# Graph attention on one core: the projection of each group moved behind its second score, copied out by VectorE, and a third early head in every fourth group

**Profiler page.** One profiled execution on the slowest core, in us unless ns is written; L12 is line 12 of the kernel. 1 busy time (PEld: TensorE's weight loads), 2 busy tenths in 40 slices (PEclk: granted clock), 3 DMA queues, 4 the chain that ended last, 5 costly groups with the idle time before them and its releaser, 6 DMA issues.

```text
span 1150.2 us, 48053 instructions
## 1 busy us (share of the span) xinstructions
PE 1119.3 (97%) x20608; PEld 873.3 (76%) x20608; DVE 875.3 (76%) x1610; ACT 871.3 (76%) x1121; POOL 1010.7 (88%) x1160
## 2 busy tenths in 40 slices
PE   5799999999999999999999999999999999999997
PEld 3578787777878777777877878778787787877876
DVE  5687777877788777887778777788778877777783
ACT  2687877878787887778778787787877778778783
POOL 3699988999789988899888998889988999888896
PEclk9799999999999999999999999999999999999999
DMA  7641514514143242333333232331414415135101
GB/s 229 183 109 32 125 29 114 137 40 112 36 125 103 48 103 76 93 94 76 76 96 100 67 92 59 120 95 48 112 48 112 114 38 123 28 81 135 40 3 56
DMA packets 70353, 100.88 MB, mean 88 GB/s; under 512 B 10496, under 2 KB 36352, under 8 KB 70144
## 3 DMA queue, kind: packets, MB, share of 16 engines
q1 hardware_dynamic: 70144, 97.82, 32.4%
HBM read 22.28 MB, written 8.39 MB: 27 GB/s over the span
## 4 chain that ended last, share of the span: by engine, by line
PE 89%; POOL 5%; SPq 2%; DMA 1%; DVE 1%; issue 1%; ACT 0%; DVEq 0%; ACTq 0%
PE scores L352 25%; PE work L367 22%; PE work L390 18%; PE work L308 10%; PE work L316 5%; PE work L328 5%; PE work L382 3%; POOL pair_sum L669 2%; SPq L206 2%; POOL ring L661 1%; POOL quad_sum L672 1%; PE work L301 1%; DMA k<-split 1%; POOL key_sum L675 1%; DMA bk_sb<-in_L_gnn_bk_dram 0%
## 5 line engine op out<-in xcount | busy, mean ns | idle before, releaser
L517 DVE CUSTOM_DVE_ANT_0 ring<-scores,mask 128x1024 f32<-128x1024 f32 x512 | 601.7, 1218 | 119.1 <-PE scores L352 117.9
L616 ACT COPY probs_t<-work 128x1024 f32<-128x1024 f32 x256 | 260.4, 1017 | 179.9 <-PE work L367 179.9
L367 PEld LDWEIGHTS work<-ident,ring 64*128 64x128 f32 x8192 | 327.0, 139 | 81.0 <-issue 28.6
L352 PE MATMUL scores<-k,q 64*128 64x512 f32 x2048 | 372.5, 441 | 9.9 <-DMA k<-ring 9.2
L661 POOL TENSOR_SCALAR ring<-ring,rowmin 128x1024 f32<-128x1024 f32 x256 | 288.3, 1126 | 77.4 <-DVE rowmin L517 77.1
L367 PE MATMUL work<-ident,ring 64*128 64x64 f32 x8192 | 344.5, 224 | 2.6 <-DVE split L484 1.8
L669 POOL TENSOR_TENSOR pair_sum<-probs_t 128x512 f32<-128x512 f32 x256 | 329.2, 1286 | 0.0
L606 ACT ACTIVATE ring<-ring,rowmin 128x1024 f32<-128x1024 f32 x256 | 291.4, 1140 | 14.3 <-DVE rowmin L517 14.3
L618 ACT ACTIVATE probs_t<-work 128x1024 f32<-128x1024 f32 x256 | 262.8, 1027 | 23.5 <-PE work L367 23.2
L390 PE MATMUL work<-probs_t,v 128*32 128x128 f32 x8192 | 248.9, 274 | 0.0
L390 PEld LDWEIGHTS work<-probs_t,v 128*32 128x32 f32 x8192 | 228.2, 111 | 0.0
(11 more groups left out here) (41 smaller groups left out, 657.1 us busy)
## 6 DMA issues: line engine op xcount, KB each, us to landing
q<-split SPq DMA_DIRECT2D x248, 128.0 KB, 2.7
k<-split SPq DMA_DIRECT2D x240, 128.0 KB, 2.8
xh<-in_x_dram SPq DMA_DIRECT2D x32, 256.0 KB, 4.3
res<-in_x_dram SPq DMA_DIRECT2D x32, 256.0 KB, 3.0
out_dram<-res SPq DMA_DIRECT2D x32, 256.0 KB, 2.2
mask<-in_adj_dram SPq DMA_DIRECT2D x8, 512.0 KB, 6.5
k<-ring SPq DMA_DIRECT2D x16, 128.0 KB, 2.8
q<-ring SPq DMA_DIRECT2D x8, 128.0 KB, 2.7
```

The lines of the kernel that those rows point to most:

```text
L352: mm = pe.matmul(scores[u % 2][:, r * QH:(r + 1) * QH], q4[half][rows, j, qt * P:(qt + 1) * P], k4[g][rows, j, part, :], start=(part == 0) ...
L367: mm = pe.transpose(banks[:, r, t * QP:(t + 1) * QP], ring[rows, u % RING, t * P:(t + 1) * P], ident[rows, rows])
L517: dve.tensor_tensor_reduce(ring[:, slot, :], scores[u % 2][:, :], mask[:, half * QT + qt, :], 1.0, 3.4e38, ALU.add, ALU.min, rowmin[:, slo ...
L616: act.copy(dst, work[WORK_OF[j]][:, :, :]).then_inc(block_taken, 1)
```

**Timings so far.**

| | us |
|---|---|
| median of three runs (1149.87 to 1151.5) | 1150.78 |
| the profiled execution | 1152.24 |
| its span, first to last instruction | 1150.2 |
| TensorE matmuls busy | 1119.3 (97%) |
| TensorE weight loads busy | 873.3 (76%) |
| VectorE busy | 875.3 (76%) |
| ScalarE busy | 871.3 (76%) |
| GpSimd busy | 1010.7 (88%) |

**Reference program.**

```
h = max(layernorm(x), 0)
q, k, v = h @ Wq + bq, h @ Wk + bk, h @ Wv + bv        # 8 heads of 32
s = q k^T / sqrt(32) + (1 - adj) * -1e9                # 1024 x 1024 per head
out = softmax(s) v
y = x + (out @ Wo + bo)
```

**Change tried.**

- **TensorE**: the projection comes after the second score of a group. The third and fourth scores then follow each other between the third and the fourth block of transposes. The fourth block waits until the projection is copied out. Head 2 now goes to `work[1]` and head 3 to `work[0]`.
- **VectorE** copies the projection out behind its second mask: v and o as before, h with its relu, and q and k with their bias into a new SBUF tile `full`. After `scale_attention` it subtracts the high half (`low_part`).
- **ScalarE** rounds the high half from `full` instead of PSUM (`high_part`), and loses the relu of h. Its early exponentials come between the blocks.
- **Head 3 is early as well in groups 3, 7, 11 and 15 of a batch.**
- The layer norm's steps come in pairs, behind the second mask. At the start VectorE waits for Wq only after all four quarters are normalised.
- The last batch has one output product more in its group 13 and one less after the end; after the last group `attend` makes the attention first and the sums second.

```
-    EARLY = (0, 2)
-    LATE = (1, 3)
+    def early(n):
+        return (0, 2, 3) if n % QT == QT - 1 else (0, 2)
...
+    LAST = PREP[:13] + [[("o", (0, 0), 0)], [("o", (0, 1), 0)], [("o", (1, 0), 0)]]
+    AFTER = ("o", (1, 1))
...
-    NORM = [(5, 6, 7, 9), (10, 11, 13, 14), (17, 18, 19, 21), (22, 23, 25, 26)]
+    NORM = [(1, 2), (3, 4), (5, 6), (6, 7)]
...
-        WORK_OF = (0, 1, 0, 1)
+        WORK_OF = (0, 1, 1, 0)
...
                 store_y(b, 0, 0)
+                if last:
+                    load_res(b, 1, 0)
                 store_y(b, 0, 1)
...
                     wait_for(pe, block_taken, U * b + u + 1)
+                    for what, arg, off in prep_of(n, first, last):
+                        prep_product(b + off, what, arg, h_bank if what == "h" else product_bank)
+
+                    wait_for(pe, block_taken, U * b + u + 2)
                     transposes(b, u + 2)
                     score_ahead(u + AHEAD + 2)
-                    wait_for(pe, block_taken, U * b + u + 2)
+                    score_ahead(u + AHEAD + 3)
+
+                    for what, arg, off in prep_of(n, first, last):
+                        prep_banks_free(b + off, what, arg)
                     transposes(b, u + 3)
-                    score_ahead(u + AHEAD + 3)
 
                     wait_for(pe, block_taken, U * b + u + 3)
...
+            attend(B - 1, GROUPS - 1, last_attention_bank)
+            add_sums(B - 1, GROUPS - 1, last_sums_bank)
...
+                    wait_for(dve, product["qk"], nth(b, what, arg))
+
+                    wait_for(dve, split_ready, nth(b, what, arg) - 1)
+                    dve.tensor_scalar(full[:, :], bank, (bq_sb if what == "q" else bk_sb)[:, g:g + 1], None,
+                                      ALU.add).then_inc(full_ready, 1)
...
+            def low_part(b, what, arg):
+
+                if what in "qk":
+                    wait_for(dve, hi_ready, nth(b, what, arg))
+                    parts_of = split_for(b, what, arg)
+                    dve.tensor_tensor(parts_of[:, 1, :], full[:, :], parts_of[:, 0, :].bitcast(F32),
+                                      ALU.subtract).then_inc(split_ready, 1)
...
+                    take_block(b, u)
+                    take_block(b, u + 1)
+                    exponential_ahead(n + 1, 0)
+                    take_block(b, u + 2)
+                    exponential_ahead(n + 1, 2)
+                    take_block(b, u + 3)
                     for what, arg, off in prep_of(n, first, last):
-                        prep_out(b + off, what, arg, h_bank if what == "h" else product_bank)
-                    exponential_ahead(u + HG + EARLY[1])
+                        high_part(b + off, what, arg)
+                    exponential_ahead(n + 1, 3)
```

More of the change, by code:

```diff
@@ L38, in graph_attention, with late, early_count, late_count @@
     REP = 2 * HG * DMA
-    EARLY = (0, 2)
-    LATE = (1, 3)
+    def early(n):
+        return (0, 2, 3) if n % QT == QT - 1 else (0, 2)
+    def late(n):
+        return tuple(j for j in range(HG) if j not in early(n))
+    EARLY_BEFORE = [sum(len(early(m)) for m in range(n)) for n in range(GROUPS + 1)]
+    def early_count(b, n, j):
+        return EARLY_BEFORE[GROUPS] * b + EARLY_BEFORE[n] + sum(i < j for i in early(n))
+    def late_count(b, n, j):
+        return HG * (GROUPS * b + n) + j - early_count(b, n, j)
     PREP = [[("q", 1, 0)], [("o", (1, 0), -1)], [("k", (1, 0), 0)], [("k", (1, 1), 0)],
[2 rows of a table removed]
[2 rows of a table added]
             [("v", (0, 0), 1)], [("v", (0, 1), 1)], [("o", (0, 0), 0)], [("o", (0, 1), 0)]]
-    AFTER = [("o", (1, 0)), ("o", (1, 1))]
+    LAST = PREP[:13] + [[("o", (0, 0), 0)], [("o", (0, 1), 0)], [("o", (1, 0), 0)]]
+    AFTER = ("o", (1, 1))
     FIRST = [("h", 0), ("h", 1), ("k", (0, 0)), ("h", 2), ("h", 3), ("q", 0), ("k", (0, 1)),
@@ L72, in prep_of @@
     def prep_of(n, first, last):
-        return [(w, a, off) for w, a, off in PREP[n]
+        return [(w, a, off) for w, a, off in (LAST if last else PREP)[n]
                 if not (first and (off < 0 or off == 0 and (w, a) in FIRST) or last and off > 0)]
@@ L95, in graph_attention @@
         split = [sb(f"split_{i}", [P, 2, QH], F32R) for i in range(2)]
+        full = sb("full", [P, QH])
         v_sb = [sb(f"v_{g}", [P, TILES, P]) for g in range(G)]
@@ L181, in spreads, with nth_full @@
             return REP * (4 * b + (count + i) // 2 - (len(FIRST_SPLIT) + i) // 2)
+        def nth_full(b, what, arg):
+            return nth(b, what, arg) - len(FIRST_SPLIT)
         def normalise_x(eng, b, q):
@@ L220, in load_x, with load_res @@
                 sp.dma_start(xh[:, q, :, :], quarter_view(x, b, q)).then_inc(x_loaded[q], DMA)
[L222 to L226, removed]
+            def load_res(b, half, p):
+                wait_for(sp, y_stored[p], DMA * (2 * b + half))
+                sp.dma_start(res[:, p, :, :], quarter_view(x, b, 2 * half + p)).then_inc(res_loaded[p], DMA)
             def store_y(b, half, p):
@@ L273, in batch @@
                     store_y(b - 1, 1, 1)
-                load_res(b, 0)
+                for p in range(2):
+                    load_res(b, 0, p)
                 spread(b, "q", 3)
@@ L280, in batch @@
                 store_y(b, 0, 0)
+                if last:
+                    load_res(b, 1, 0)
                 store_y(b, 0, 1)
-                load_res(b, 1)
+                if not last:
+                    load_res(b, 1, 0)
+                load_res(b, 1, 1)
             for b in range(B):
@@ L370, in transposes, with add_sums, attend @@
                             mm.then_inc(block_ready, 1)
-            def attend(b, n):
+            def add_sums(b, n, bank):
+                wait_for(pe, sums_added, late_count(b, n, HG))
+                wait_for(pe, exp_ready, early_count(b, n, HG))
+                for j in range(HG):
+                    if j in early(n):
+                        slot = (HG * n + j) % SUMS
+                        mm = pe.matmul(bank[j * HD:(j + 1) * HD, :], rowsum[:, slot:slot + 1].broadcast_to([P, HD]),
+                                       ident[:, :], start=True, stop=True)
+                    else:
+                        mm = pe.matmul(bank[j * HD:(j + 1) * HD, :], ones[:, :], key_sum[:, n % 2, j // 2, :, :],
+                                       start=True, stop=True)
+                mm.then_inc(summed, 1)
+            def attend(b, n, bank):
                 g = n // (GROUPS // G)
@@ L376, in attend @@
                 wait_for(pe, v_ready, nth(b, "v", (g, 1)))
[L377 to L387, removed]
                 for t in range(TILES):
                     for j in range(HG):
-                        mm = pe.matmul(work[1][j * HD:(j + 1) * HD, 0, 0:P], v_sb[g][:, t, j * HD:(j + 1) * HD],
+                        mm = pe.matmul(bank[j * HD:(j + 1) * HD, :], v_sb[g][:, t, j * HD:(j + 1) * HD],
                                        probs_t[:, n % 2 * HG + j, :, t, :], start=(t == 0), stop=(t == TILES - 1))
@@ L544, in _ @@
             for n, (what, arg) in enumerate(FIRST):
-                prep_out(0, what, arg, first_banks[n % len(first_banks)])
+                first_out(what, arg, first_banks[n % len(first_banks)])
             for u in range(AHEAD):
@@ L728, in batch @@
                         bias_res(b, 0, n - 8)
+                    if last and n >= GROUPS - 2:
+                        bias_res(b, 1, n - GROUPS + 2)
             for b in range(B):
                 batch(b, b == 0, b == B - 1)
-            for p in range(2):
-                bias_res(B - 1, 1, p)
 _INS = ["x", "adj", "L0_gnn_Wq", "L0_gnn_bq", "L0_gnn_Wk", "L0_gnn_bk", "L0_gnn_Wv", "L0_gnn_bv", "L0_gnn_Wo", "L0_gnn_bo"]
```

186 lines of the change are left out of this document (100 added, 86 removed), and 4 rows, old and new, of the table PREP.

**Effect.** Faster: a run takes 2.2% less time than it did.

The changed kernel takes **1124.9 us** (median of 4 runs, 1123.71 to 1126.13) against 1150.32 for the kernel before on the same chip: a ratio of 0.9778, 95% interval [0.9761, 0.9795], 2.2% faster. The forecast was 1135.7, so the time lies inside the range of 1117 to 1154, but the gain is 25.4 us where 15 were priced. It is just outside the forecast's own 1125 to 1146 and nearer to the faster rival's 1116.8 than to 1135.7; the pieces of a group tell which of the two mechanisms it was. The profiled execution took 1126.13 us, its span 1124.3.

What follows compares the result with a forecast made beforehand. TensorE's own sequence was taken to bound the kernel; -16.5 (new order) + 5.3 (late projections) - 0.8 (start) - 3.1 (end) = -15.1 us gave 1135.7 us, with its own range 1125 to 1146 and an overall range 1117 to 1154.

Steps and rivals of the forecast that it cites:

- the faster rival: On TensorE, third transposes (T2) pay nothing behind the projection: -34 us, 1116.8 us; chance 0.15.
- What bounds the kernel, and the waits removed: TensorE's sequence sets the time; third and fourth scores (S7, S8) stop waiting for VectorE's masks: -0.30 us a group.
- T2 at +0.16, A at nothing: On TensorE, third transposes behind the projection cost +0.16 us; sums (A) behind the fourth transposes cost 0, at most 0.16.
- The slower rival: Projection to T2 and T3 to sums each cost a change of shape: 1154.6 us, 1166.4 with dearer S8; chance 0.18.
- The ScalarE rival: ScalarE replaces VectorE as the wait: T0 waits 0.06 us, 15 projections about 0.5 more; about 1150 us; chance 0.10.
- S8 behind S7 at no saving: On TensorE, the fourth score directly behind the third still costs 0.52 us: change 0, upper bound 0.10.
- The late projections, +5.3 us: Behind a third early exponential on ScalarE, block 0 ends late and the projection starts 0.35 us late, 15 times.
- The third early head "worth nothing while GpSimd has room": Work that the third early exponential takes off GpSimd gains nothing, GpSimd being busy 125.70 us of a batch.
- T3 waiting for VectorE: Fourth transposes wait for VectorE's copy-out if relu and layer norm steps together exceed 1.44 us; a sign of being wrong.
- Start and end: Start: no wait for the fourth Wq quarter, -0.8 us; end: attention first, one product moved, -3.1 us.

Runs made afterwards that it cites:

- (1): The changed kernel with the projection back behind the fourth score, copy-out behind the fourth mask, third early head kept: 1162.28 us, 1.0094 to the kernel before.
- (7): The changed kernel with the third score first behind the projection, then third transposes, fourth score, fourth transposes: 1155.99 us, 1.0038 to the kernel before.
- run 6: The changed kernel with all layer norm steps moved from ahead of the copy-out to the end of VectorE's group: 1119.76 us, 0.973 to the kernel before.
- Version 11: On top of run 6, a third early head in every second group instead of every fourth: 1120.14 us, 0.9742 to the kernel before.
- (3): The changed kernel with two early heads in every group and no third one: 1132.83 us, 0.9841 to the kernel before.
- after: The changed kernel itself, as in the diff: 1124.9 us, 0.9778 to the kernel before.
- run 10: On top of run 6, one useless two-column VectorE instruction ahead of each copy-out, reading from PSUM: 1120.86 us, 0.9744 to the kernel before.
- run 5: The changed kernel with the mean subtracted directly and VectorE adding the epsilon from a tile, with two SBUF inputs: 1122.43 us, 0.9754 to the kernel before.
- 9: On top of run 6, one useless two-column VectorE instruction ahead of each copy-out, reading from SBUF: 1141.88 us, 0.993 to the kernel before.
- (4): The changed kernel with the mean subtracted directly and GpSimd instead of VectorE adding the epsilon: 1134.26 us, 0.9854 to the kernel before.

**Why the prediction was right, and where its steps missed.**

- **What bounds the kernel, and the waits removed: right.** TensorE's order set the time, S7 and S8 waited for the masks, the move took those waits away, and undoing it brought them back (1).
- **T2 at +0.16, A at nothing: right.** 0.64 and 0.36 in the chain. The price is one change of shape, not two: 0.14 of it went to a score when that came first (7). The slower rival, both boundaries in full, is out, and so is the faster one, T2 paying nothing. The ScalarE rival is out as well: T0 takes 0.64 where it took 0.65, so it waits for nobody. The Trainium skill's rule that a change of tiling mode drains TensorE (TensorEngine Tiling (Array Packing), Tiling Modes, Key Properties), counted as one change more in a group, agrees with these rows.
- **S8 behind S7 at no saving: mis-sized.** The two take 0.98, not 1.04, so a plain group gains 0.21 and not 0.14. Groups 2, 6, 10 and 14 gain about 0.1 more: in the kernel before S8 began 0.09 later there, a wait that a sum made from one group doesn't hold. Without T3's waits, as run 6 has it, the mean over all 16 groups is 0.24, and 118 x 0.24 = 28 us instead of 16.5.
- **The late projections, +5.3 us: mis-sized.** The step took ScalarE's durations as the pace of its instructions. In the trace they overlap: the high half is 0.62 long and the exponential starts 0.50 behind it, and a block starts 0.89 behind the block before it, where 1.02 was taken. Block 0 behind a third exponential ends 0.06 late at most, 0.35 was priced. Version 11, with twice as many, shows the same 0.06.

```profile
1011.72 0.62 ACT L674 CAST split<-full 128x512 fp32r<-128x512 f32 x1
1012.22 1.16 ACT L680 ACTIVATE ring<-ring,rowmin 128x1024 f32<-128x1024 f32 x1
...
1013.37 1.01 ACT L690 COPY probs_t<-work 128x1024 f32<-128x1024 f32 x1
1014.26 1.04 ACT L692 ACTIVATE probs_t<-work 128x1024 f32<-128x1024 f32 x1
```

- **The third early head "worth nothing while GpSimd has room": wrong.** It is worth 7 to 8 us (3). GpSimd's 125.70 us of a batch left 13 us on the mean, but a shorter group leaves less, and the output's bias and the key sums have due times that a mean doesn't show.
- **T3 waiting for VectorE: named as what would make the prediction wrong, not priced, and it came true.** The step set 1.44 us in hand against the relu and the layer norm steps, and gave the layer norm no length. T3 waits in groups 2, 4 and 7; by run 6 that costs 0.17 + 0.37 + 0.47 = 1.01 us a batch, 6 us in batches 1 to 6. The kernel before already showed the cause: `minus_mean` took 266 ns on the mean there, from 164 to 610, and the prediction used none of the three numbers. Moving the steps (6) made the kernel 5 us faster.
- **Start and end.** The end gained 3.4 us, 3.1 were priced: the 2.13 for the key sum are gone, the last product waits 1.50 for the scaled attention where 1.24 was taken. The start's -0.8 can't be seen: the wait for the fourth quarter of h is gone, but the first scores wait for the DMAs that bring k in both kernels, up to 5.38 us now and 5.88 before. The first group's T0 begins at 36.14 instead of 35.70, and over the runs here it begins anywhere from 34.67 to 36.14.

Put together by what was measured: 118 x -0.24 = -28, T3's waits +6, the end -3.4, the later first T0 +0.4, in all -25 of the span's -25.9. That the time fell into the range is in part luck, owed to errors of both signs: the pair of scores and ScalarE's pace were priced too dear, the later S8 of four groups was left out, and the wait for VectorE was priced at nothing.

**What to carry to other kernels.**

Before work is moved behind a wait, look at the instructions that stand ahead of the awaited one on its engine, and at the spread of their durations, not only the mean: here a small one whose longest was several times its shortest was waiting for another engine. An engine with 10% to spare over a batch can still be what an edit leans on; take its help away in a run before calling it free. And price an engine by the distance from one start to the next, not by durations that overlap.

**What the runs showed of the hardware.**

Some VectorE instructions that touch SBUF alone take turns with GpSimd's, for whole instructions. In after 15 of 32 `minus_mean` take over 0.25 us, and each ends 0.02 to 0.03 us behind a GpSimd instruction. It goes the other way too: GpSimd's `quad_sum`, 0.74 us alone, takes 1.06 where VectorE's `low_part` (two SBUF inputs) came first, as it did for all 29 of the 224 that take over 0.9 us; and `low_part`, 0.68 alone, had itself waited for `pair_sum`:

```profile
876.06 1.29 POOL L747 TENSOR_TENSOR pair_sum<-probs_t 128x512 f32<-128x512 f32 x1 [1.31 <-ACT probs_t L692]
877.42 1.06 POOL L750 TENSOR_TENSOR quad_sum<-pair_sum 128x256 f32<-128x256 f32 x1
```

```profile
877.03 0.86 DVE L570 TENSOR_TENSOR split<-full,split 128x512 fp32r<-128x512 f32 x1
```

What reads PSUM (copy-out, relu, masks, the instruction of run 10) keeps its length beside GpSimd, and so do the two batch-norm instructions, which read SBUF. The Trainium skill (SBUF — State Buffer, SBUF: two separate sides) has the rule: a port pair that the two share is locked by whichever starts first, for its whole instruction, where VectorE's has two SBUF inputs or runs in a two-port mode. Runs 5, 9 (695 ns on the mean from SBUF) and 10 (157 ns from PSUM) and the rows above agree with it; in which mode an instruction ran, no trace here shows.

Subtracting the mean with `subtract`, straight from `moments`, made GpSimd's normalising take 1268 ns instead of 600 (4), and 1227 in run 5. Two things changed there, the operation and the place of its scalar, and no run tells which of them it was.
